# Opening the second gradient phase with three tiles of gates and values in PSUM banks that are used later

## The edit

In the second step (`step` is 1) the gates, values and, for tile 1, turned h of the first three tiles get banks of their own: gates of tile 0, 1, 2 in psG, psE and `sums` 0; values in psU, psB and `sums` 1; turned h of tile 1 in `sums` 2. `gate`, `value`, `tanh`, `slope`, `twice_swish` and `hidden` of tiles 0 to 2 (`ahead` = 3), and `turn_h`, `high_hT`, `high_h`, `low_hT` and `value_slope` of tiles 0 and 1 (`opened` = 2), are issued in a fixed order before the slots, and the slots leave them out. ScalarE's copy for `projh` comes behind tanh and slope of tiles 0 and 1. The first users of the borrowed banks (`error(0)`, `back(0)` and the first of each sum) wait for the last readers of what was lent. In the first step nothing changes.

```diff
--- before.py
+++ after.py
@@ -1076,6 +1076,14 @@
 
 
         total = psB[:, 0:3]
+
+
+        ahead, opened = (3, 2) if step else (0, 0)
+        bank_G = {1: psE[:, :, :].rearrange("p a d -> p (a d)"), 2: sums[:, 0, :]} if step else {}
+        bank_U = {1: psB[:, :], 2: sums[:, 1, :]} if step else {}
+        gates = lambda t: bank_G.get(t, psG[:, :])
+        vals = lambda t: bank_U.get(t, psU[:, :])
+        turned_h = lambda t: sums[:, 2, :] if step and t == 1 else psH[:, :]
         sx, made, used = k.n["x"], k.n["made"], k.n["used"]
         turned_sum = [ps_bank[:, :].rearrange("p (n d) -> p n d", d=P) for ps_bank in (psG, psU, psH)]
         turned_in_psum = step * len(k.NS_PSUM) + 1
@@ -1163,13 +1171,13 @@
                 act.wait_ge(g["FG"], base + t + 1)
                 if t > 1:
                     act.wait_ge(g["sw"], base + t - 1)
-                act.activation(th[:, t % 2, :], psG[:, :], ACT.Tanh, scale=0.5).then_inc(g["th"], 1)
+                act.activation(th[:, t % 2, :], gates(t), ACT.Tanh, scale=0.5).then_inc(g["th"], 1)
 
             def slope(t):
                 act.wait_ge(g["FG"], base + t + 1)
                 if t > 1:
                     act.wait_ge(g["w1"], base + t - 1)
-                act.activation(sp[:, t % 2, :], psG[:, :], ACT.Derivative_silu).then_inc(g["sp"], 1)
+                act.activation(sp[:, t % 2, :], gates(t), ACT.Derivative_silu).then_inc(g["sp"], 1)
 
             def high_du(t):
                 if front and t == 0:
@@ -1190,7 +1198,7 @@
                 p = t // PAIR
                 if p > 1:
                     act.wait_ge(g["E"], pair_base + p - 1)
-                act.activation(hTh[:, p % 2, :, half(t)], psH[:, :].rearrange("p (c d) -> p c d", d=P), ACT.Copy).then_inc(g["hTh"], 1)
+                act.activation(hTh[:, p % 2, :, half(t)], turned_h(t).rearrange("p (c d) -> p c d", d=P), ACT.Copy).then_inc(g["hTh"], 1)
 
             def high_h(t):
                 act.wait_ge(g["h"], base + t + 1)
@@ -1217,17 +1225,27 @@
             if step:
 
                 act.activation(k.pTh[:, :], k.projT[:, :], ACT.Copy).then_inc(g["pTh"], 1)
+                tanh(0)
+                slope(0)
+                tanh(1)
+                slope(1)
                 act.activation(flat(k.projh[:, :, :]), flat(k.proj[:, :, :]), ACT.Copy).then_inc(g["projh"], 1)
+                high_hT(0)
+                high_h(0)
+                tanh(2)
+                slope(2)
+                high_hT(1)
+                high_h(1)
 
             def in_slot(tile, pair):
                 tile(high_dg, 6)
                 pair(high_d, 5)
                 tile(high_du, 6)
-                tile(high_hT, 2)
+                tile(high_hT, 2, opened)
                 pair(high_dT, 4)
-                tile(high_h, 2)
-                tile(tanh, 0)
-                tile(slope, 0)
+                tile(high_h, 2, opened)
+                tile(tanh, 0, ahead)
+                tile(slope, 0, ahead)
 
             def after_slot(s):
                 if s == NT:
@@ -1262,32 +1280,34 @@
                 if front and t == 0:
                     pe.wait_ge(f["xTs"], 4)
                     pe.wait_ge(f["gvl"], 1)
-                if t:
-                    pe.wait_ge(g["sw"], base + t)
-                mm3(pe, psG[:, :], k.kTh[:, cols(t)], k.kTl[:, cols(t)], gvh[:, 0:HID], gvl[:, 0:HID]).then_inc(g["FG"], 1)
+                if t >= ahead and t:
+
+                    pe.wait_ge(g["sw"], base + (t - ahead + 1 if t == ahead else t))
+                mm3(pe, gates(t), k.kTh[:, cols(t)], k.kTl[:, cols(t)], gvh[:, 0:HID], gvl[:, 0:HID]).then_inc(g["FG"], 1)
 
             def value(t):
                 if front and t == 0:
                     pe.wait_ge(f["gvl"], 2)
-                if t:
-                    pe.wait_ge(g["h"], base + t)
-                    pe.wait_ge(g["w1"], base + t)
-                mm3(pe, psU[:, :], k.kTh[:, cols(t)], k.kTl[:, cols(t)], gvh[:, HID:2 * HID], gvl[:, HID:2 * HID]).then_inc(g["FU"], 1)
+                if t >= ahead and t:
+                    pe.wait_ge(g["h"], base + (t - ahead + 1 if t == ahead else t))
+                    pe.wait_ge(g["w1"], base + (t - ahead + 1 if t == ahead else t))
+                mm3(pe, vals(t), k.kTh[:, cols(t)], k.kTl[:, cols(t)], gvh[:, HID:2 * HID], gvl[:, HID:2 * HID]).then_inc(g["FU"], 1)
 
             def turn_h(t):
                 if front and t == 0:
                     pe.wait_ge(f["vTa"], 2)
                 pe.wait_ge(g["h"], base + t + 1)
-                if t:
-                    pe.wait_ge(g["hTl"], base + t)
+                if t >= opened and t:
+                    pe.wait_ge(g["hTl"], base + t - (step and t == 2))
                 for n in range(NC):
-                    last = pe.transpose(psH[:, n * P:n * P + P], h[:, t % 2, n * P:n * P + P], ident[:, :])
+                    last = pe.transpose(turned_h(t)[:, n * P:n * P + P], h[:, t % 2, n * P:n * P + P], ident[:, :])
                 last.then_inc(g["HT"], 1)
 
             def error(p):
                 pe.wait_ge(g["hTl"], base + PAIR * (p + 1))
                 if step and p == 0:
                     pe.wait_ge(g["projl"], step)
+                    pe.wait_ge(g["sw"], base + 2)
                 if front and p == 0:
                     pe.wait_ge(f["vTs"], 1)
                     pe.wait_ge(f["projl"], 1)
@@ -1310,6 +1330,8 @@
                 pe.wait_ge(g["dTl"], pair_base + p + 1)
                 if step and t == 0:
                     pe.wait_ge(g["pTl"], step)
+                    pe.wait_ge(g["h"], base + 2)
+                    pe.wait_ge(g["w1"], base + 2)
                 if front and t == 0:
                     pe.wait_ge(f["kTh"], 4)
                     pe.wait_ge(f["pTl"], 1)
@@ -1322,6 +1344,8 @@
                 p = t // PAIR
                 if front and t == 0:
                     pe.wait_ge(f["kl"], 3)
+                if step and t == 0:
+                    pe.wait_ge(g["hTl"], base + 2)
                 pe.wait_ge(g["hl"], base + t + 1)
                 pe.wait_ge(g["dl"], pair_base + p + 1)
                 mm3(pe, sums[:, 2, :], dh[:, p % 2, half(t)], dl[:, p % 2, half(t)], hh[:, t % HOLD, :], hl[:, t % HOLD, :],
@@ -1330,6 +1354,9 @@
             def value_sum(t):
                 if front and t == 0:
                     pe.wait_ge(f["kl"], 4)
+                if step and t == 0:
+                    pe.wait_ge(g["h"], base + 3)
+                    pe.wait_ge(g["w1"], base + 3)
                 pe.wait_ge(g["dul"], base + t + 1)
                 mm3(pe, sums[:, 1, :], k.kh[:, t, :], k.kl[:, t, :], duh[:, t % 2, :], dul[:, t % 2, :],
                     t == 0, t == NT - 1).then_inc(g["A_val"], 1)
@@ -1338,23 +1365,34 @@
                 if front and t == 0:
                     pe.wait_ge(f["kl"], 4)
                     pe.wait_ge(f["vTs"], 2)
+                if step and t == 0:
+                    pe.wait_ge(g["sw"], base + 3)
                 pe.wait_ge(g["dgl"], base + t + 1)
                 mm3(pe, sums[:, 0, :], k.kh[:, t, :], k.kl[:, t, :], dgh[:, t % 2, :], dgl[:, t % 2, :],
                     t == 0, t == NT - 1).then_inc(g["A_gate"], 1)
 
             def in_slot(tile, pair):
-                tile(gate, 0)
+                tile(gate, 0, ahead)
                 pair(error, 3)
                 tile(proj_sum, 5)
-                tile(turn_h, 1)
+                tile(turn_h, 1, opened)
                 tile(back, 4)
-                tile(value, 0)
+                tile(value, 0, ahead)
                 tile(gate_sum, 6)
                 pair(turn_error, 3)
                 tile(value_sum, 6)
 
             if front:
                 front.on_tensor(pe)
+            if step:
+                gate(0)
+                value(0)
+                gate(1)
+                value(1)
+                gate(2)
+                turn_h(0)
+                value(2)
+                turn_h(1)
             slots(in_slot, front and (lambda s: front.tensor_in_slot(pe, s)))
             if front:
                 pe.wait_ge(f["kTh"], front.UNITS)
@@ -1379,7 +1417,7 @@
                 dve.wait_ge(g["sp"], base + t + 1)
                 if t >= KEEP:
                     dve.wait_ge(g["du"], base + t - KEEP + 1)
-                dve.scalar_tensor_tensor(sw[:, t % KEEP, :], th[:, t % 2, :], 1.0, psG[:, :], ALU.add, ALU.mult).then_inc(g["sw"], 1)
+                dve.scalar_tensor_tensor(sw[:, t % KEEP, :], th[:, t % 2, :], 1.0, gates(t), ALU.add, ALU.mult).then_inc(g["sw"], 1)
 
             def hidden(t):
                 dve.wait_ge(g["sw"], base + t + 1)
@@ -1388,19 +1426,19 @@
 
                     dve.wait_ge(g["HT"], base + t - 1)
                     dve.wait_ge(g["hl"], base + t - 1)
-                dve.scalar_tensor_tensor(h[:, t % 2, :], psU[:, :], 0.5, sw[:, t % KEEP, :], ALU.mult, ALU.mult).then_inc(g["h"], 1)
```

(25 more changed lines are left out.)

## What the kernel has to compute

```python
def loss_fn(p):
    h = swish(k_ttt @ p['gate']) * (k_ttt @ p['val'])      # 2048 x 512
    pred = h @ p['proj']                                   # 2048 x 128
    return jnp.mean((pred - v_ttt) ** 2)

for _ in range(2):
    grads = jax.grad(loss_fn)(theta)
    theta = {kk: theta[kk] - LR * newton_schulz(grads[kk]) for kk in theta}
```

## Baseline

| | |
|---|---|
| time, median (lowest) | 375.34 us (375.21) |
| profiled execution, its time and the span of its slowest core | 375.18 us, 373.4 us |
| spans of the cores | 370.7 to 373.4 us |
| busy share of the span: PE, PEld, DVE, ACT, POOL | 94%, 76%, 69%, 60%, 53% |
| mean granted clock of the cores | 0.986 to 0.995 of full speed |
| second gradient phase opens (first gate product) | 152.24 us |

### One profiled run, no edit

One profiled execution on the slowest core, in us unless ns is written; L12 is line 12 of the kernel. 1 busy time (PEld: TensorE's weight loads), 2 busy tenths in 40 slices (PEclk: granted clock), 3 DMA queues, 4 the chain that ended last, 5 costly groups with the idle time before them and its releaser, 6 DMA issues. The chain is left out here.

```text
span 373.4 us, 6695 instructions; the slowest of 8 cores (370.7 to 373.4 us)
## 1 busy us (share of the span) xinstructions
PE 349.4 (94%) x2149; PEld 284.0 (76%) x2149; DVE 257.7 (69%) x652; ACT 225.8 (60%) x524; POOL 199.0 (53%) x206
## 2 busy tenths in 40 slices
PE   7998899999999789799999999989999879999987
PEld 7875678888888677568888888879786646787776
DVE  4798897777867544689777786654657857688434
ACT  2679686567674546577656767446723668677412
POOL 2425667877787334448787779818633213424300
PEclk9999999999999999999999999999999999999977
DMA  6100000000000020000000000008000000000000
GB/s 169 52 0 1 2 0 2 2 2 1 0 2 0 0 66 1 0 2 2 1 1 2 1 2 0 1 3 258 26 0 3 0 0 2 4 1 2 2 2 15
DMA packets 6987, 5.83 MB, mean 16 GB/s; under 512 B 1060, under 2 KB 6438, under 8 KB 6824
## 3 DMA queue, kind: packets, MB, share of 16 engines
q1 hardware_dynamic: 6948, 5.39, 5.1%
q10 hardware_dynamic: 4, 0.00, 0.0%
HBM read 5.26 MB, written 0.13 MB: 14 GB/s over the span
## 5 line engine op out<-in xcount | busy, mean ns | idle before, releaser
L1118 POOL TENSOR_TENSOR g_dgl<-g_dg,g_dgh 128x512 fp32r<-128x512 f32 x28 | 36.3, 1296 | 21.7 <-ACT g_dgh L1186 21.7
L1118 POOL TENSOR_TENSOR g_hl<-work,g_hh 128x512 fp32r<-128x512 f32 x32 | 41.5, 1296 | 6.9 <-ACT g_hh L1199 6.9
L1118 POOL TENSOR_TENSOR g_dul<-g_du,g_duh 128x512 fp32r<-128x512 f32 x32 | 41.9, 1310 | 2.9 <-ACT g_duh L1180 2.9
L1166 ACT ACTIVATE work<-g_G 128x512 f32<-128x512 f32 x32 | 19.2, 600 | 39.7 <-PE g_G L67 39.6
L1998 POOL TENSOR_SCALAR t_pr<-t_pr,t_rinv 128x512 f32<-128x512 f32 (+1 forms) x32 | 18.3, 587 | 30.2 <-DVE t_rinv L2176 30.1
L1403 DVE TENSOR_TENSOR g_hTl<-g_H,g_hTh 128x512 fp32r<-128x512 f32 x32 | 22.1, 690 | 17.3 <-ACT g_hTh L1193 17.2
L1382 DVE SCALAR_TENSOR_TENSOR work<-work,g_G 128x512 f32<-128x512 f32 x32 | 21.8, 683 | 14.3 <-ACT work L1166 9.4
L1186 ACT ACTIVATE g_dgh<-g_dg 128x512 fp32r<-128x512 f32 x32 | 20.3, 635 | 7.5 <-DVE g_dg L1433 7.5
L1433 DVE TENSOR_TENSOR g_dg<-g_B,g_w 128x512 f32<-128x512 f32 x32 | 21.8, 683 | 4.1 <-PE g_B L67 4.1
L1391 DVE SCALAR_TENSOR_TENSOR work<-g_U,work 128x512 f32<-128x512 f32 x32 | 21.8, 682 | 2.2 <-POOL g_hl L1118 2.1
L1193 ACT ACTIVATE g_hTh<-g_H 128x512 fp32r<-128x512 f32 x32 | 19.4, 607 | 5.6 <-PE g_H L1284 5.6
(11 more groups left out here) (383 smaller groups left out, 1094.6 us busy)
## 6 DMA issues: line engine op xcount, KB each, us to landing
raw_wqkv<-in_w_qkv SPq DMA_DIRECT2D x1, 1536.0 KB, 6.7
x<-in_x SPq DMA_DIRECT2D x4, 256.0 KB, 4.8
raw_we<-in_We SPq DMA_DIRECT2D x1, 512.0 KB, 5.7
wout<-in_w_out SPq DMA_DIRECT2D x1, 512.0 KB
mask<-in_mask SPq DMA_DIRECT2D x1, 384.0 KB
gv<-in_ttt_gate SPq DMA_DIRECT2D x1, 256.0 KB, 5.6
gv<-in_ttt_val SPq DMA_DIRECT2D x1, 256.0 KB, 5.8
proj<-in_ttt_proj SPq DMA_DIRECT2D x1, 256.0 KB, 6.1
```

The lines of the kernel that those rows point to most:

```text
L1118: pool.tensor_tensor(dst, src, high.bitcast(F32), ALU.subtract).then_inc(made, 1)
```

## A guess before measuring

TensorE was taken as full from 168 us, with VectorE pacing the opening before it. First error product 0.8 to 1.7 us earlier, second 1.0 to 2.0, all kept: 375.3 - 1.5 = 373.8 us, range 372.9 to 375.0.

## Timing with the edit

About level: a run takes 0.32% less time than it did.

| | before | after |
|---|---|---|
| time, median | 375.20 us | 373.89 us |
| ratio of the times, 95% interval | | 0.9968 (0.9953 to 0.9982) |
| span of the slowest core in the profiled execution | 373.4 us | 372.4 us |
| mean span of all cores | 372.37 us (152 spans, measured beside the experiments) | 370.74 us (40 spans) |
| first gate product to first error product | 9.45 us | 7.98 us |

One of the six executions of each kernel ran slow (396.96 and 413.09 us), and the ratio leaves these two out. The last three lines are distances between weight loads in the profiled executions. They agree within 0.05 us on the eight cores of one execution, so they are a far finer measure of the opening than the time is.

What follows compares the result with a forecast made beforehand.

Steps and rivals of the forecast that it cites:

- the second pair's error product: Second gradient phase: begins 1.0 to 2.0 us earlier than 168.44 us; TensorE has no room afterwards, so all is kept.
- the tanh of gate(1): Opening of the second gradient phase: gate(1) ready at about 154.6 us instead of 156.2.
- the chain of before: Behind the second hTl: the old sequence mostly repeats, tanh and slope waits of 0.3 to 0.5 us shrinking a little.
- the way to the slow side: Opening: GpSimd's projl or waits in series hold the first error until 162.2 us, giving 375.9 us; no separate chance given.
- the pacer: Opening: VectorE, at 0.60 us per instruction, sets the pace; second hTl near 159.3 to 160.2 us instead of 160.93.
- The sum: Whole kernel: 375.3 - 1.5 = 373.8 us, with the opening's gain kept through the later phases.

## Looking back

### Why the prediction was right

**The main cause.** The opening of the second gradient phase was held by products that waited for the last readers of their single PSUM bank. With banks of their own for three tiles, gate(1) starts 1.5 instead of 3.0 us after the first gate product, the first error product 7.98 instead of 9.45 us after it, and the last gradient sum 89.62 instead of 91.21 us after it. With the banks alone, and the old issue order, the phase was 1.13 us shorter than before; with the new order alone, and no bank lent, it was 3.5 us longer (378.64 against 375.11 us in time). So the banks bring most of the gain. The order brings the other 0.46 us, and only on top of the banks. In the old order the turning of h(0) stands ahead of value(1) on TensorE, which then starts 4.1 instead of 2.2 us after the opening, and the first hTl ahead of h(1) on VectorE; how the 0.46 us divides between these and the place of ScalarE's copy for `projh` is not shown. What holds for the waits (a product does not start in a bank before its readers are done) is also what the Trainium skill asks for in "PSUM — Partial Sum Buffer", section "PSUM bank collisions raise a hardware error": guard PSUM by bank (strictly by bank and quadrant), not by address. The gate that started 0.05 us after its bank's last reader had ended in the trace before (155.19 us, against 154.45 + 0.69) agrees. No run here leaves such a guard out, so what happens without one is not shown.

**Where the kernel is bound.** The prediction said that TensorE is full from the second pair's error product on, so that every tenth won before it stays. That held to a hundredth of a microsecond: the mean over the eight cores is 1.58 us at the second error product and 1.59 us at the end of the phase, with TensorE busy for 80.6 of the 82 us from 168 us on.

**The opening's parts.** The prediction had the tanh of gate(1) 1.6 us earlier; it starts 1.57 us earlier after the opening (155.18 - 152.80 against 156.19 - 152.24). It gave the first error product 0.8 to 1.7 us and the second 1.0 to 2.0; they were 1.47 and 1.58. It said that behind the second hTl the chain of before mostly repeats, with slightly shorter waits: from there to the second error product it is 7.39 us instead of 7.51, though the fourth sw no longer waits for its slope (0.46 us in the kernel before) and the third hTl waits longer for its turned h (0.64 instead of 0.29 us). As the way to the slow side it named GpSimd's low part of proj, and low_hT(1) behind twice_swish(2). The first started at 156.86 us and took 1.29, so it was done 2.6 us before the error product that needed it; the second costs the second hTl 0.27 us, as told next.

**What paces it.** The prediction said that VectorE becomes the pacer, at 0.60 us a step, and that ScalarE's work adds some tenths to a microsecond. Between the first sw at 154.98 us and the second hTl at 160.01 VectorE runs nine instructions back to back: 5.03 us for eight steps, where 4.8 was reckoned. The 0.23 us more is not ScalarE's, for which VectorE waits nowhere in this stretch: the two steps from an sw to the h that reads it take 0.72 us each (155.70 - 154.98, 157.62 - 156.90), the others 0.59 to 0.61. As a cause the pacer was too simple. With two VectorE instructions, w(1) and sw(2), taken from ahead of the second hTl it came only 0.27 us sooner, since the chain from h(1) over its turning on TensorE to ScalarE's copy ends almost as late. And what was moved behind it delayed h(2) by 1.05 us and the end of the phase by 0.57. Two chains end within 0.3 us of each other here, and VectorE's whole work up to the fourth hTl counts, not only that ahead of the second.

**The sum.** The prediction took 1.5 us off and gave 373.8 us; measured were 373.89 us and a ratio that stands for 0.7 to 1.8 us. That the gain is kept to the end holds for the average: over all cores the spans fell by 1.63 us (372.37 to 370.74), which is the gain of the phase. The slowest core fell by about 1.3 us, which the interval does not tell from 1.6. The slowest core is a matter of the clock behind the phase as well. Here are core 7, the slowest of the changed kernel, then core 5, its fastest; the third number from the end of a line is the granted clock:

```profile
282.00:302.00 20.00, 17.10 (x83) 12.85 (x83) 13.41 (x55) 10.97 (x29) 5.34 (x11) 0.91 0.00 0
...
352.00:373.00 21.00, 16.38 (x102) 13.60 (x101) 8.11 (x33) 4.16 (x11) 0.70 (x1) 0.84 0.03 7
```

```profile
282.00:302.00 20.00, 16.81 (x89) 12.14 (x88) 13.92 (x53) 11.24 (x30) 5.36 (x11) 1.00 0.00 0
...
352.00:373.00 21.00, 12.80 (x83) 10.27 (x81) 7.82 (x32) 4.16 (x11) 0.70 (x1) 0.90 0.03 7
```

From the last gradient sum to the end core 7 needs 130.0 us (372.4 - 242.4) and core 5 127.9 us (369.1 - 241.2). That is no new cost of the change: the slowest core of the kernel before needs 130.0 us too (373.4 - 243.4), with a deeper fall at the very end (0.76, where its core 1 had 0.90):

```profile
352.00:373.00 21.00, 17.99 (x103) 14.99 (x102) 8.26 (x33) 4.25 (x12) 0.70 (x1) 0.76 0.03 7
```

Another part of the spread arises ahead of the changed code: core 7 opens the phase at 152.77 us and core 5 at 151.56, and from 120 to 136 us the clock was 0.89 on core 7 and 1.00 on core 5; in the kernel before it was 0.89 there on cores 2, 4 and 7. What is new is a fall behind the phase. Between 282 and 302 us it fell on no core of the kernel before and on three of the changed one. It fell there on no core with the order alone, on one with banks for the gates alone, on two with all banks in the old order, and on three with w(1) and sw(2) moved: the kernels whose phase ends earlier show more such cores. With one profiled execution of each this is a coincidence worth noting and not a cause shown; it stays open.

### What to carry to other kernels

When a pipeline fills, look for PSUM banks whose own work begins later and let the first tiles use them, but only if the engine that runs the products has no room later: here the gain was then what the first full-rate product was advanced, to 0.01 us. Change the issue order with the banks, as an in-order engine turns a bank that is not free into a wait for everything behind it (3.5 us lost here). Judge a gain of this size by a distance inside the trace on all cores, repeatable here to 0.05 us, since the slowest core's time moves by about a microsecond with its clock: in the kernel before, cores with a mean clock of 0.995, 0.991 and 0.986 had mean spans of 371.2, 372.0 and 373.2 us.

### What the runs showed of the hardware that was not expected

TensorE's clock can fall in this opening. With banks for the gates alone, core 4 and core 1 ran the same program; on both, TensorE was idle for 1.54 us ahead of the second turning of h, and busy for only 1.4 of the 3 us from 156 to 159. Two stretches of core 4, then of core 1:

```profile
156.00:159.00 3.00, 1.43 (x7) 0.77 (x6) 2.41 (x5) 2.09 (x4) 2.56 (x2) 0.92 0.00 0
159.00:162.00 3.00, 3.00 (x10) 2.52 (x10) 2.28 (x5) 1.12 (x2) 0.87 (x1) 0.51 0.00 0
```

```profile
156.00:159.00 3.00, 1.42 (x8) 0.86 (x7) 2.42 (x5) 2.09 (x4) 2.47 (x2) 1.00 0.00 0
159.00:162.00 3.00, 3.00 (x20) 2.40 (x19) 2.59 (x5) 2.19 (x4) 1.31 (x1) 1.00 0.00 0
```

Core 4's clock fell to about half (0.51), its lower level of 1.2 GHz, and it made 10 products where core 1 made 20. Its matmuls followed each other every 0.43 us:

```profile
158.81 1.08 PE L1303 MATMUL g_H<-ident,work 128*128 128x128 f32 x4 [1.54 <-DVE g_hTl L1441]
...
160.12 0.63 PE L66 MATMUL g_U<-gvl,kTh 128*128 128x512 f32 x1
160.55 0.63 PE L67 MATMUL g_U<-gvh,kTl 128*128 128x512 f32 x1
```

At the full clock of the changed kernel they come every 0.23 us (155.68, 155.92, 156.15). It cost core 4 1.14 us and core 0, whose clock fell too, 1.45 us by the end of the phase (91.66 and 91.97 against 90.52), more than the 0.69 us won. With the new order and no bank lent, where TensorE idled 2.10 us on the slowest core, the clock fell in the opening on all eight cores (0.89 over the time from 152 to 168 us). It did not in the kernel before nor in the changed one (1.00 from 152 to 168 us on all eight). The Trainium skill, "TensorE: Matmul & The Clock Gate", section "HAM oscillation — how this bites in real kernels", tells of the same thing where TensorE waits for transfers: an idle gap brings the engine back to half rate and the next products start cold. Cores 0 and 4 agree in that products ran at half rate right behind a gap, which here was a wait for a PSUM bank. But the other six cores had the same gap of 1.54 us and kept a clock of 1.00, so the gap alone does not decide it; what does is not shown.
